# Linear-attention kernel: the V projection writes another pair of PSUM banks, and two steps swap at the start of each macro chunk

## What was changed

`emit_A_v` accumulates in bN0 and bN1 in place of bP0 and bP1, and its guards and its two copies on ScalarE change with it. In the first chunk of a macro chunk `emit_A_v` now stands ahead of `emit_A_pkT`, the transposes of phi_k. No arithmetic is added or taken away.

```diff
--- before.py
+++ after.py
@@ -735,28 +735,28 @@
                 p = c % 2
                 cm = c % MC
                 for bk in (0, 1):
-                    gP[bk].before_write("pe")
+                    gN[bk].before_write("pe")
                 g_xnfm.before_read("pe")
                 if c == 0:
                     K.wait("pe", wt_evt["Wv"])
                 for kc in range(8):
                     for bk in (0, 1):
                         K.pe(lambda e, kc=kc, bk=bk, cm=cm: e.matmul(
-                            bP[bk][:, :], xn_fm[:, kc, 128 * cm:128 * (cm + 1)],
+                            bN[bk][:, :], xn_fm[:, kc, 128 * cm:128 * (cm + 1)],
                             wt["Wv"][:, kc, 512 * bk:512 * (bk + 1)],
                             start=(kc == 0), stop=(kc == 7)), sig=(kc == 7 and bk == 1))
                 ev_v = ("pe", K.cnt["pe"])
                 for bk in (0, 1):
-                    gP[bk].wrote(ev_v)
+                    gN[bk].wrote(ev_v)
                 g_xnfm.read(ev_v)
                 g_vsb[p].before_write("act")
                 evs = []
                 for bk in (0, 1):
-                    gP[bk].before_read("act")
+                    gN[bk].before_read("act")
                     ev = K.act(lambda e, bk=bk, p=p: e.copy(
                         v_sb[p][:, :].rearrange("p (h w) -> p h w", w=66)[:, 8 * bk:8 * (bk + 1), 0:64],
-                        bP[bk][:, :].rearrange("p (h w) -> p h w", w=64)))
-                    gP[bk].read(ev)
+                        bN[bk][:, :].rearrange("p (h w) -> p h w", w=64)))
+                    gN[bk].read(ev)
                     evs.append(ev)
                 g_vsb[p].wrote(*evs)
 
@@ -891,8 +891,8 @@
                             emit_normalize(0, cc)
                         xe = [emit_xnT(m, cc, ev_nmr) for cc in range(MC)]
                     emit_qk(m, xe)
+                    emit_A_v(c)
                     emit_A_pkT(c)
-                    emit_A_v(c)
                     emit_scores(c, 0)
                     emit_mask(c, 0)
                     emit_scores(c, 1)
```

## What the kernel has to compute

```python
xn = _layernorm(x)                        # x: (32, 2048, 1024) f32
q, k, v = xn @ Wq.T, xn @ Wk.T, xn @ Wv.T # 16 heads of 64
phi_q, phi_k = elu(q) + 1.0, elu(k) + 1.0
# scan over the 2048 positions of a sequence, for each head:
S = S + phi_k[:, None] * v[None, :]
z = z + phi_k
out = (phi_q @ S) / (sum(phi_q * z) + EPS)
# then
attn = out @ Wo.T + bo
ffn  = xn @ W_tt + bias                   # W_tt: tensor-train weights, real and imaginary parts
y = x + attn + ffn
```

## Where the time went without the edit

| what | value |
|---|---|
| median of 3 runs | 2348.2 us (2346.91 to 2349.97) |
| the profiled execution | 2349.63 us; span of its slowest core 2348.1 us |
| spans of the 8 cores | 2338.9 to 2348.1 us |
| mean granted TensorE clock | 0.855 to 0.858 |
| busy: TensorE matmul, VectorE, ScalarE | 1813.2 us (77%), 968.5 us (41%), 549.4 us (23%) |
| chain that ended last: TensorE, VectorE, ScalarE | 66%, 20%, 8% |

### One profiled run, no edit

How to read it: one execution, slowest core, us unless ns; L and a number is a source line. 1 busy time by engine, 2 the same in 40 slices (tenths; PEclk the granted TensorE clock), 3 DMA queues, 4 the chain that set the end, 5 groups by cost and what they waited for, 6 DMA issues and landing times.

```text
span 2348.1 us, 33428 instructions; the slowest of 8 cores (2338.9 to 2348.1 us)
## 1 busy us (share of the span) xinstructions
PE 1813.2 (77%) x11792; PEld 915.9 (39%) x11792; DVE 968.5 (41%) x2148; ACT 549.4 (23%) x885; POOL 19.3 (1%) x35
## 2 busy tenths in 40 slices
PE   2455778787888778787877878788887878787787
PEld 1202434444344434444344444434443443444443
DVE  0155433444444434444344344444443443444333
ACT  2432212222112212222122212211221322122120
POOL 2000000000000000000000000000000000000000
PEclk9999879797988889797888879798887978788897
DMA  7201010101101010101101010110101010110000
GB/s 127 46 1 36 19 54 1 55 19 37 36 19 54 19 54 1 55 19 37 36 19 54 1 55 19 37 36 19 55 19 50 5 44 29 37 36 19 28 1 36
DMA packets 23548, 77.82 MB, mean 33 GB/s; under 512 B 2832, under 2 KB 2848, under 8 KB 23392
## 3 DMA queue, kind: packets, MB, share of 16 engines
q1 hardware_dynamic: 9216, 33.56, 4.4%
q10 hardware_dynamic: 9216, 33.56, 3.9%
q0 software_dynamic: 4960, 8.57, 2.5%
HBM read 50.53 MB, written 33.55 MB: 36 GB/s over the span
## 4 chain that ended last, share of the span: by engine, by line
PE 66%; DVE 20%; ACT 8%; issue 5%; DMA 1%; POOL 0%; DVEq 0%; ACTq 0%; POOLq 0%
PE bP L744 13%; PE bP L685 12%; PE bP L530 10%; PE bP L690 9%; PE bN L530 8%; DVE sc_sb L579 4%; DVE out L714 3%; DVE att_tok L640 3%; ACT pk_tok L776 2%; ACT v_sb L756 2%; PE bT L657 2%; PE bT L494 2%; PE bT L769 2%; DVE xn_fm L503 1%; PE bS L565 1%
## 5 line engine op out<-in xcount | busy, mean ns | idle before, releaser
L685 PE MATMUL bP<-wt_Wo,att_fm 128*128 128x512 bf16 x1024 | 279.3, 434 | 66.8 <-ACT v_sb L756 50.2
L744 PE MATMUL bP<-wt_Wv,xn_fm 128*128 128x512 bf16 x1024 | 316.8, 478 | 0.6
L635 DVE TENSOR_SCALAR den_t<-bN 128x4 f32<-128x4 f32 x256 | 41.3, 161 | 468.1 <-PE bN L612 440.9
L690 PE MATMUL bP<-wstg,xn_fm 128*128 128x512 bf16 x1024 | 231.5, 379 | 0.0
L579 DVE TENSOR_TENSOR sc_sb<-bS,mask 128x512 bf16<-128x512 f32 x256 | 176.9, 691 | 100.2 <-PE bS L565 92.9
L685 PEld LDWEIGHTS bP<-wt_Wo,att_fm 128*128 128x128 bf16 x1024 | 108.5, 110 | 227.4 <-issue 149.0
L539 ACT ACTIVATE xn_tok<-bP 128x512 bf16<-128x512 f32 x128 | 76.4, 597 | 483.3 <-PE bP L530 402.4
L744 PEld LDWEIGHTS bP<-wt_Wv,xn_fm 128*128 128x128 bf16 x1024 | 119.4, 120 | 174.1 <-issue 114.6
L756 ACT CAST v_sb<-bP 128x512 bf16<-128x512 f32 x128 | 74.9, 585 | 316.6 <-PE bP L744 314.6
L690 PEld LDWEIGHTS bP<-wstg,xn_fm 128*128 128x128 bf16 x1024 | 100.2, 98 | 120.8
L530 PE MATMUL bP<-xn_fm,wt_Wq 128*128 128x512 bf16 x512 | 124.9, 400 | 27.7 <-DVE out L714 26.8
(11 more groups left out here) (103 smaller groups left out, 1824.7 us busy)
## 6 DMA issues: line engine op xcount, KB each, us to landing
x<-L_attn_x SPq DMA_DIRECT2D x64, 512.0 KB, 4.5
y<-out ACTq DMA_DIRECT2D x64, 512.0 KB, 4.2
wstg<-L_attn_Wq POOLq DMA_DIRECT2D x4, 512.0 KB, 11.5
wstg<-L_attn_Wk POOLq DMA_DIRECT2D x4, 512.0 KB, 21.6
wstg<-L_attn_Wv POOLq DMA_DIRECT2D x4, 512.0 KB, 11.9
wstg<-L_attn_Wo POOLq DMA_DIRECT2D x4, 512.0 KB, 11.9
ident<-c_ident POOLq DMA_DIRECT2D x1, 32.0 KB, 6.9
mask<-c_mask POOLq DMA_DIRECT2D x1, 32.0 KB, 7.0
```

Source lines behind the costliest of these rows:

```text
L685: K.pe(lambda e, ic=ic, bk=bk: e.matmul(bP[bk][:, :], att_fm[:, ic, :], wt["Wo"][:, ic, 512 * bk:512 * (bk + 1)], start=(ic == 0), stop=Fa ...
L690: K.pe(lambda e, kc=kc, bk=bk, cmb2=cmb2: e.matmul(bP[bk][:, :], xn_fm[:, kc, 128 * cmb2:128 * (cmb2 + 1)], m_sb[:, kc, 512 * bk:512 * (bk ...
L744: K.pe(lambda e, kc=kc, bk=bk, cm=cm: e.matmul(bP[bk][:, :], xn_fm[:, kc, 128 * cm:128 * (cm + 1)], wt["Wv"][:, kc, 512 * bk:512 * (bk + 1 ...
```

## A guess before measuring

The prediction took TensorE to bound the chunks that the change touches. From 2348.2 us it took 50.2 for the waits and added 2 for what the change adds: 2300 us, between 2287 and 2318.

## Measured

Change in run time: -2.3%.

With the change the kernel takes 2294.1 us (median of 9 runs) against 2347.7 us before (10 runs): the ratio is 0.9768, with a 95% interval from 0.9754 to 0.9782. By that ratio it is 54.5 us less (0.0232 times 2347.7), between 51.2 and 57.8 us. The profiled execution took 2297.35 us, with spans of 2278.6 to 2295.8 us.

A forecast was written before the change was run, and what follows sets the result against it.

The forecast's parts named there:

- TensorE stands still 50.2 us: Third and fourth chunks: the output projection's 32 waits for V's copies, 1.57 us each, go; 50.2 us gained.
- the sum: Whole kernel: 2348.2 us before, minus 50.2 for the waits, plus 2 allowed for what the change adds, gives 2300.
- The bN banks were free by then: Third and fourth chunks: bN's last reader is the division that the transposes ahead of V already wait for; no size given.
- The copies of V run beside the output projection: Third and fourth chunks: ScalarE copies V out while the output projection runs on TensorE; no separate size given.
- In the second chunk the first numerators wait for V's copies: Second chunk: copies end about 1190.3, hidden since the chain waits until 1191.51; shares the 2 us allowance.
- In the first chunk the swap neither gains nor loses: First chunk: V into bN1 waits for the last phi_k, as the transposes did; shares the 2 us allowance.
- The strongest way to the other side is the clock: 32 output projections slowing from 3.61 to 6.45 us would cost 91 us against 50 gained: 2389 us; slower, chance 0.03.

## Afterwards

### Why the prediction was right

The main cause of the measured outcome is a wait that is gone. Before, the output projection of the third and fourth chunk of each macro chunk accumulated in the two banks that V had just filled, and TensorE stood still 32 times, 50.2 us in all, until ScalarE had copied V out. With V in the other pair of banks there is no such wait, and the kernel takes 2294.1 us against 2347.7 us (ratio 0.9768, 0.9754 to 0.9782). Two runs show it. With the other banks in these 32 places alone the kernel took 2292.5 us. With the other banks there, but the output projection still held back by V's copies through the guards of before, the waits were 50.0 us again and the three fastest executions took 2346.1 to 2347.9 us, where the kernel before took 2346.7 us beside them.

- *TensorE stands still 50.2 us; with V in the other pair the wait goes, and what follows moves up by the whole of it.* Right, and a little too small. From the start of V's copies to the start of the copy of the transposed phi_k one third chunk took 10.13 us before and 8.42 us after, at full granted clock on both sides: 1.71 us gained, where the idle time between the rows gave 1.54. The difference lies in how idle time is counted: a matmul of this form has a row of 0.38 us, but in a full stream the next one starts 3.45/16 = 0.216 us after it, so each stop costs 0.16 us that the row shows as busy. 32 times 0.16 us is 5 us: the term was 50.2 us and should have been 55. That 55 stands so near the 54.5 us measured is partly luck, since two terms that the sum did not have nearly cancel: in the fourth chunks a new wait took back some 6 us, and V ran some 10 us shorter (below). On the 2.4 GHz level the Trainium skill (TensorE: Matmul & The Clock Gate, section "Wait — 56ns, not 53.3ns?") gives 215.7 ns from start to start for 512 columns; the 0.216 us here agrees.

- *The bN banks were free by then.* Right. After the change no wait of V for the division that reads these banks appears among TensorE's waits; V's long waits are the 36.0 us for phi_k in the first chunks.

- *The copies of V run beside the output projection.* Right: in the third chunk V's matmuls ended at 1181.51 us and the output projection began there, while the copies took 1.17 us of ScalarE in the same 8.42 us window. For reading PSUM while a matmul runs, the Trainium skill (PSUM — Partial Sum Buffer, section "Summary: rules for kernel authors") advises a different bank; in this chunk that was worth the 1.71 us above.

- *In the second chunk the first numerators wait for V's copies, but the chain there waits for the copy of the transposed phi_k.* Right: they waited 11.6 us in 19 places, and the interval that ends with the second chunk's state sums grew by 1.3 us over 16 macro chunks. Without the new banks in that chunk those waits are gone and the time is the same, 2292.5 us.

- *In the first chunk the swap neither gains nor loses.* Right, and it hangs on the banks. From the last phi_k to the state sums it took 7.20 us before and 7.18 after, and without the swap the changed kernel has ratio 0.9791 (0.9755 to 0.9826). The last phi_k reads bN1, so V in bN1 starts no sooner than the transposes could. The same swap on the old banks, where bP1 is read out two steps earlier, let V start right behind the k projection and shortened this stretch to 4.72 us; that kernel has ratio 0.9778 (0.9757 to 0.9799). The prediction did not look at what the choice of banks gives up there.

- *What the sum did not have: the fourth chunk.* It gained 1.96 us each (31.3 us over 16) against 1.68 us in the third. V itself took 4.75 us on the mean in place of 5.38, 10 us over 16; in the chunk shown here it ran at a granted clock of 0.74 where it had been 0.65. Part of that was lost again: the output projection met a new wait, for VectorE's copy of the transposed attention, which stands behind the statistics of the next macro chunk in VectorE's order. From the start of V's last matmul to the output projection it is 0.62 us there and 0.22 in the third chunk, so the new wait took back 0.40 us, 6 us over 16 (start, us, instruction [idle before <-releaser], after the change):

```profile
676.60 0.21 DVE L455 BATCH_NORM_AGGREGATE mv<-st 128x2 f32<-128x12 f32 x1
676.85 0.69 DVE L665 COPY att_fm<-bT 128x1024 bf16<-128x1024 bf16 x1
677.39 1.20 ACT L756 CAST v_sb<-bN 128x512 bf16<-128x512 f32 x2 [5.20 <-PE bN L744]
...
677.68 3.61 PE L685 MATMUL bP<-wt_Wo,att_fm 128*128 128x512 bf16 x16 [0.38 <-DVE att_fm L665]
```

  On the cores with complete records the idle time for that copy grew from 16.6 us in 17 places to between 20.2 and 21.5 us in 29 to 32.

- *The strongest way to the other side is the clock.* The fear was that the output projection behind V would run at the lower clock, 6.45 us for 16 matmuls in place of 3.61. It did not come about: behind V the granted clock was 1.00 before and after. That the clock can cost more than the wait did show, in another place. In the changed kernel with the wait put back as an extra one ahead of the output projection's others, it lasted 1.90 us each in place of 1.57, and the kernel took 2407.8 us, some 60 us more than before, while the output projections right behind V still took 3.61 us. Of this 9 us are the wait, and 48 us are equal matmuls that ran longer at the lower clock (the output projections, by those at the start of the macro chunks, 303.2 us in place of 279.3, q's matmuls in bP0 and bP1 143.5 in place of 124.9, V 322.4 in place of 316.8).

### What to carry to other kernels

Where one accumulation follows another through the same PSUM banks and TensorE waits for the copy between them, look for a pair whose last reader ends earlier, and look place by place: here bN was the better pair behind the divisions and bP the better one behind the q and k projections. Price a stop of TensorE from start to start of its matmuls, since the idle time of the rows leaves out the end of the last one. When a wait ends sooner, ask which wait ends next: here it was VectorE's copy behind the statistics, and in each fourth chunk it took back 0.40 us.

### What the runs showed of the hardware

A wait that is 0.33 us longer in 31 places, in sum 9 us, went together with 48 us more for the same matmuls at the lower clock, on all 8 cores alike (spans 2391.3 to 2406.2 us against 2338.9 to 2348.1 us) and at nearly the same mean granted clock (0.857). The mean hides where the clock was low. From the state sums of the fourth chunk to those of the next first one the granted clock was 0.839 in place of 0.858, and these stretches took 1204.9 us in place of 1153.0; from the third chunk to the fourth it was 0.856 in place of 0.787, and the time there hardly moved (382.8 us in place of 383.9). The loss thus lay far from the waits that were changed: q's matmuls in bP0 and bP1, at the start of the macro chunk, took 444 ns each in place of 400. What shifted the clock is not settled. The kernel whose guards alone kept the old wait (50.0 us in all) had no such loss, so the new banks in the third and fourth chunk are not the reason; but that kernel also has the old banks and the old order in the first two chunks, and the longer wait and these were not tried apart.
